# Forty dummy matmuls ahead of the first convolution, in a conv-and-MLP kernel on eight cores

## The chip, the cores and the metric

The kernel runs on the 8 cores of one Trainium2 chip. Each core computes one image of the batch, and the cores do not talk to each other. The metric is the device time in microseconds of the slowest core. Before the change the median of three runs is 85.96 us (85.22 to 86.05).

## The reference

For an image of 256 channels and 64 x 64 positions:

```
x = x + conv3x3(ln_c(x))        # ln_c: each position's 256 channels to mean 0, variance 1
                                # conv3x3: depthwise, all nine taps 1/9
t = x as 4096 tokens of 256
t = t + ffn(ln_t(t))            # ln_t: again a layer norm over the 256 channels
```

The `ffn` reads a few columns of each token: two 16-wide one-hot fields that are decoded to nibbles, a third one, and some operator flags. It runs two small three-layer MLPs of width 80 on them (one for "add", one for "sub"), chooses one result by the flags, rounds it to a digit, and adds a one-hot of that digit and a carry to some columns of its input. All else of the input passes through unchanged.

## The kernel before

**Layout.** The image lies with 128 partitions (64 rows times the parity of the column) and 32 slots (pairs of columns) of 256 channels. A second copy, `xin`, is shifted by one column and has 33 slots. With that, a 3 x 3 box sum over two slots (one "group", 512 columns of the matmul) is two matmuls with two 128 x 128 band matrices (`bandf` in f32 for groups 0 to 8, `band` in f16 with a high and a low part for groups 9 to 15). In the trace each f32 matmul shows as two MATMUL records with two LDWEIGHTS, so an f32 group has four of each.

**Stages.** `xin` comes in by five chunks of slots and the unshifted `x` by five others (`A_CHUNKS`, `B_CHUNKS`), all issued by SP at the start, in one order and without waits. For each `xin` chunk DVE takes the statistics (`x_statistics`, L423), ACT takes a square root (`in_root_of`, L880), DVE makes gain and shift (L457 to L486), and ACT, DVE and POOL normalise slots (`norm`, L891 and L258). PE then runs `convolve(gr)` (L1071 for f32, L1076 for f16) into one of two PSUM banks, and DVE adds the result to `x` (`add_convolution`, L433) and takes the output's statistics (L438). From there the features of a chunk are built on POOL (`operators`, `features`), transposed by PE (L1092), and run through the three layers of the MLPs on PE (L1107, L1118, L1127, L1137, L1142) with ACT's ReLU between. Digits and the one-hot are added by DVE and POOL, and SP stores halves of the chunks.

**Order.** Nothing plans the order at run time: every engine has one list of calls, written out by hand, and semaphores between the engines. Around the change it is this. PE's list begins with `convolve(0)` to `convolve(7)`. `convolve(gr)` waits for the normalised slots that it reads and, from group 2 on, until the bank that it writes has been read, that is until `add_convolution(gr - 2)` is done. DVE's list has, after the statistics of the third `xin` chunk, these calls in this order: `add_convolution(0)` (which waits for the first chunk of `x` to land and for group 0), `in_variance(2)` (L457), `in_root_inverse(2)` (L463), `add_convolution(1)`, `in_quotient(2)`, `x1_statistics(0)`, and so on. What stands behind a waiting call in DVE's list waits with it. The PSUM bank `BANK_Y`, which the change writes, is first used by `layer2_rest(0)`, long after.

Of the kernel before, what the change touches and what calls it, by code (L numbers as in the profile page):

```python
# [7 lines left out]
BF16 = mybir.dt.bfloat16  # L8
# [10 lines left out]
P = 2 * H  # L19
# [9 lines left out]
N_OUT = len(B_CHUNKS)  # L29
B_MAX = max(hi - lo for lo, hi in B_CHUNKS)  # L30


PIECES = ((0, 3),) + tuple((j, j + 2) for j in range(3, IN_SLOTS, 2))

# [49 lines left out]
BANK_CONV, BANK_FT, BANK_L1, BANK_L2, BANK_Y = 0, 2, 3, 5, 7  # L84
# [26 lines left out]
def split_of(slot):  # L111
    return next(i for i, (lo, hi) in enumerate(SPLITS) if lo <= slot < hi)
# [7 lines left out]
def build(nc, xin_d, x_d, weights_d, cst_d, band_d, bandf_d, out_d):  # L120
    with ExitStack() as ctx:
        def sb(name, shape, dt):
            return ctx.enter_context(nc.sbuf_tensor(name, shape, dt))

        def sem(name):
            return ctx.enter_context(nc.semaphore(name))
# [47 lines left out]
        val = sb("val", [P, SLOTS, NV], BF16)  # L174
        feat = sb("feat", [P, SLOTS, P], BF16)
        featT = sb("featT", [P, SLOTS * P], BF16)
        h1 = sb("h1", [P, QUADS, 512], F32)
        h2 = sb("h2", [P, QUADS, 512], F32)
        h2r = sb("h2r", [P, 512], F32)
# [9 lines left out]
        ps = ctx.enter_context(nc.psum_tensor("ps", [P, 8, 512], F32))  # L189
        ftp = ps[:, BANK_FT, :].bitcast(BF16)  # L190

        cst_loaded = sem("cst_loaded")
        w_loaded = sem("w_loaded")
        band_loaded = sem("band_loaded")
# [50 lines left out]
        def wait_normalised(eng, i):  # L245

            lo, hi = PIECES[i]
            eng.wait_ge(n_ready[i], hi - lo)
# [152 lines left out]
        def _(v):  # L401
# [3 lines left out]
            fc = Chain(v, feat_steps_v)  # L405
            in_st, out_st = Chain(v, in_stats), Chain(v, out_stats)

            v.memset(eps[:, 0:1], QUARTER * VAR_SCALE * EPS_IN).then_inc(eps_set, 1)
            v.memset(eps[:, 1:2], QUARTER * EPS_OUT).then_inc(eps_set, 1)

# [640 lines left out]
        @block.tensor  # L1051
        def _(pe):

            def convolve(gr):

                if gr == 0:
                    pe.wait_ge(bandf_loaded, 16)
                if gr == F32_GROUPS:
                    pe.wait_ge(band_loaded, 16)
                bank = ps[:, BANK_CONV + gr % 2, :].rearrange("p (w c) -> p w c", w=GROUP)  # L1060
                k = gr * GROUP
                if gr < F32_GROUPS:
                    wait_normalised(pe, gr)
                else:
                    pe.wait_ge(lo_ready[split_of(k + GROUP)], 1)
                    pe.wait_ge(lo_ready[split_of(k)], 1)
                if gr >= 2:
                    pe.wait_ge(x1_done, gr - 1)
                if gr < F32_GROUPS:
                    for i in range(2):  # L1070
                        ins = pe.matmul(bank, bandf[:, i, :], xin[:, k + i:k + i + GROUP, :], start=i == 0, stop=i == 1)  # L1071
                    ins.then_inc(conv_done, 1)
                    return
                k -= SPLIT_LO
                for n, (src, i) in enumerate(((nhi, 0), (nlo, 0), (nhi, 1), (nlo, 1))):
                    ins = pe.matmul(bank, band[:, i, :], src[:, k + i:k + i + GROUP, :], start=n == 0, stop=n == 3)  # L1076
                ins.then_inc(conv_done, 1)
# [69 lines left out]


            convolve(0)
            convolve(1)  # L1150
            convolve(2)
            convolve(3)
            convolve(4)
# [154 lines left out]
```

## Time and profile before

| | before |
|---|---|
| median of three runs | 85.96 us (85.22 to 86.05) |
| the profiled execution's own time | 85.57 us |
| span of its slowest core (3), first to last instruction | 83.8 us |
| spans of the eight cores | 81.9 to 83.8 us |
| PE busy, core 3 | 59.1 us, 71% of the span |
| DVE, ACT, POOL busy | 59.6, 57.3, 40.0 us |
| DMA, mean rate over the span | 161 GB/s |

The time holds 1.77 us that lie outside the slowest core's span (85.57 less 83.8). Times in the trace are counted from the first instruction of the core in question. PE is TensorE's matmuls, PEld its weight loads, DVE the vector engine, ACT the scalar engine, POOL GpSimd; L1071 is line 1071 of the kernel before.

### The profile page before, as it was taken

The page shows a single profiled execution, that of the slowest core. Times are in us where ns is not written, and L with a number is a line of the kernel's source. Part 1 is how long each engine was busy: PE and PEld are TensorE (multiplying, and loading weights), DVE is VectorE, ACT ScalarE, POOL GpSimd, SP SyncE. Part 2 cuts the span into 40 slices and gives each one's busy share as a digit, 9 for nine tenths or more (in the row PEclk, how much of TensorE's full clock was granted, in tenths as well). Part 3 has the DMA queues.
Part 4 walks back from the last instruction along what each step waited for, and adds up shares of the span by engine and source line. Part 5 has one row for each costly group of instructions (what it writes and reads, how often), then busy time and mean ns, then how long its engine had stood idle before and what let it go on. Part 6 is the DMA issues. An engine that isn't in the chain of part 4 may idle for free.

```text
span 83.8 us, 1251 instructions; the slowest of 8 cores (81.9 to 83.8 us)
## 1 busy us (share of the span) xinstructions
PE 59.1 (71%) x316; PEld 27.2 (32%) x316; DVE 59.6 (71%) x185; ACT 57.3 (68%) x121; POOL 40.0 (48%) x116
## 2 busy tenths in 40 slices
PE   0000003999948779969988899969999999999200
PEld 0000002344413142434435343336542553666100
DVE  0116890874998899999996799997999919610650
ACT  6001129240099699999997999969899986897400
POOL 7200001130000288974799526957826888538800
PEclk9999999999999999999999999999999999999965
DMA  0998999999999983000600000000000089999185
GB/s 10 241 182 266 332 283 322 316 303 339 354 340 347 314 309 135 2 0 4 183 4 8 0 0 4 0 0 0 0 0 0 12 255 286 285 281 270 43 227 168
DMA packets 10518, 13.45 MB, mean 161 GB/s; under 512 B 400, under 2 KB 8976, under 8 KB 9872
## 3 DMA queue, kind: packets, MB, share of 16 engines
q1 hardware_dynamic: 10512, 13.39, 52.7%
q8 instruction: 2, 0.03, 0.1%
q14 instruction: 4, 0.03, 0.1%
HBM read 9.19 MB, written 4.19 MB: 160 GB/s over the span
## 4 chain that ended last, share of the span: by engine, by line
PE 34%; DVE 21%; POOL 13%; DMA 11%; ACT 8%; issue 6%; SPq 2%; POOLq 0%; DVEq 0%
DMA consts<-cst 11%; PE ps L1118 10%; PE ps L1071 7%; ACT xin L891 5%; POOL feat L338 4%; DVE out_stat L438 4%; PE ps L1142 4%; PE ps L1137 3%; DVE x L433 3%; DVE in_stat L423 3%; PE ps L1127 3%; PE ps L1107 3%; PE ps L1076 2%; DVE g L531 2%; DVE nlo L272 1%
## 5 line engine op out<-in xcount | busy, mean ns | idle before, releaser
L1071 PE MATMUL ps<-xin,bandf 128*128 128x512 f32 x36 | 19.1, 678 | 16.3 <-ACT xin L891 15.3
L1118 PE MATMUL ps<-h,wsb 128*128 128x384 f32 (+2 forms) x40 | 17.2, 527 | 0.0
L423 DVE BATCH_NORM_STATS2 in_stat<-xin 128x6 f32<-128x512 f32 x17 | 11.1, 695 | 8.0 <-DMA xin<-xoff 7.9
L891 ACT ACTIVATE xin<-xin,norm_shift,norm_gain 128x256 f32<-128x256 f32 x25 | 13.2, 591 | 5.1 <-DVE norm_shift L486 5.1
L1071 PEld LDWEIGHTS ps<-xin,bandf 128*128 128x128 f32 x36 | 7.4, 217 | 26.5 <-issue 23.5
L907 ACT ACTIVATE x<-x,shift,gain 128x256 f32<-128x256 f32 x24 | 13.1, 598 | 0.0
L433 DVE TENSOR_TENSOR x<-ps,x 128x512 f32<-128x512 f32 x16 | 10.8, 677 | 3.0 <-PE ps L1076 1.3
L934 ACT ACTIVATE h<-ps 128x384 f32<-128x384 f32 (+2 forms) x20 | 10.3, 513 | 1.6 <-PE ps L1118 1.2
L438 DVE BATCH_NORM_STATS2 out_stat<-x 128x6 f32<-128x512 f32 x16 | 10.8, 691 | 0.0
L927 ACT ACTIVATE h<-ps 128x384 f32<-128x384 f32 (+2 forms) x20 | 9.4, 506 | 0.2
L295 POOL TENSOR_TENSOR ut<-x,out_stat 128x12 f32<-128x12 f32 (+2 forms) x5 | 1.5, 291 | 16.6 <-DVE shift L525 16.6
L880 ACT ACTIVATE in_root<-in_stat,eps 128x8 f32<-128x8 f32 (+2 forms) x5 | 1.5, 298 | 9.7 <-DVE in_stat L423 9.7
L1118 PEld LDWEIGHTS ps<-h,wsb 128*128 128x128 f32 x40 | 6.6, 190 | 4.4 <-issue 3.9
L553 DVE STREAM_TRANSPOSE yt<-ps 128x192 f32<-128x192 f32 (+2 forms) x5 | 1.9, 389 | 6.9 <-PE ps L1142 6.9
L338 POOL TENSOR_TENSOR feat<-val,msk 128x198 bf16<-128x198 bf16 (+2 forms) x10 | 6.3, 658 | 0.4
L769 POOL TENSOR_TENSOR w_rest<-wsb,w 128x256 f32<-128x256 f32 x1 | 0.7, 669 | 11.6 <-ACT w L864 11.6
L1107 PE MATMUL ps<-featT,w 128*128 128x192 bf16 (+2 forms) x40 | 5.7, 253 | 0.5 <-ACT featT L918 0.3
L1076 PE MATMUL ps<-nhi,band 128*128 128x512 f16 x14 | 5.3, 379 | 0.9 <-DVE x L433 0.9
L1076 PE MATMUL ps<-nlo,band 128*128 128x512 f16 x14 | 5.3, 379 | 0.0
L1107 PEld LDWEIGHTS ps<-featT,w 128*128 128x128 bf16 x40 | 3.2, 97 | 6.0 <-issue 2.2
L918 ACT ACTIVATE featT<-ps 128x768 bf16<-128x768 bf16 (+2 forms) x5 | 4.2, 847 | 0.7 <-PE ps L1092 0.7
L1142 PE MATMUL ps<-h,wsb 128*32 128x192 f32 (+2 forms) x80 | 4.5, 343 | 0.0
(86 smaller groups left out, 101.3 us busy)
## 6 DMA issues: line engine op xcount, KB each, us to landing
xin<-xoff SPq DMA_DIRECT2D x3, 1024.0 KB, 15.7
x<-x SPq DMA_DIRECT2D x2, 1024.0 KB, 20.5
out<-x SPq DMA_DIRECT2D x4, 512.0 KB, 4.2
x<-x SPq DMA_DIRECT2D x2, 768.0 KB, 18.9
out<-x SPq DMA_DIRECT2D x4, 384.0 KB, 2.9
xin<-xoff SPq DMA_DIRECT2D x1, 512.0 KB, 6.9
x<-x SPq DMA_DIRECT2D x1, 512.0 KB, 24.8
out<-x SPq DMA_DIRECT2D x2, 256.0 KB, 2.4
```

The costliest lines, as they stand in the source:

```text
L338: ins = eng.tensor_tensor(by_part[:, :, 0:PARTS, m * NV:(m + 1) * NV], over(val[:, lo:hi, :].unsqueeze(2), shape), over(mask, shape), ALU. ...
L423: in_st.count(v.bn_stats(in_stat[:, j:j + 2, :].rearrange("p w n -> p (w n)"), xin[:, j:j + 2, :].rearrange("p w c -> p c w")))
L433: v.tensor_tensor(cols, ps[:, BANK_CONV + gr % 2, :].rearrange("p (w c) -> p w c", w=GROUP), cols, ALU.add).then_inc(x1_done, 1)
L438: out_st.count(v.bn_stats(out_stat[:, gr * GROUP:(gr + 1) * GROUP, :].rearrange("p w n -> p (w n)"), x1[:, gr * GROUP:(gr + 1) * GROUP, :] ...
L891: eng.activation(xin[:, j, :], xin[:, j, :], ACT.Identity, bias=norm_shift[:, j:j + 1], scale=norm_gain[:, j:j + 1]).then_inc(n_ready[piec ...
L907: ins = eng.activation(x1[:, k, :], x1[:, k, :], ACT.Identity, bias=shift[:, k:k + 1], scale=gain[:, k:k + 1])
L927: act.activation(h1[:, q, 0:width_of(b)], ps[:, BANK_L1 + q % 2, 0:width_of(b)], ACT.Relu).then_inc(h1_ready, 1)
L934: act.activation(h2[:, q, 0:width_of(b)], ps[:, BANK_L2 + q % 2, 0:width_of(b)], ACT.Relu).then_inc(h2_ready, 1)
L1071: ins = pe.matmul(bank, bandf[:, i, :], xin[:, k + i:k + i + GROUP, :], start=i == 0, stop=i == 1)
L1076: ins = pe.matmul(bank, band[:, i, :], src[:, k + i:k + i + GROUP, :], start=n == 0, stop=n == 3)
L1107: ins = pe.matmul(ps[:, BANK_L1 + q % 2, m * half:(m + 1) * half], w1[:, m, :], featT[:, at:at + half], start=True, stop=True)
L1118: pe.matmul(ps[:, BANK_L2 + q % 2, 0:width_of(b)], w2[:, 0:MAIN], h1[:, q, 0:width_of(b)], start=True, stop=True).then_inc(l2_done, 1)
```

## The change

DVE's list gets a new first call that zeroes a tile of 128 x 512 bf16, and PE's list begins with a wait for it and 40 matmuls of the tile with itself into the bank `BANK_Y`. Nothing reads their result. No other call is changed or moved.

```diff
+WARM = 40
...
+        blank = sb("blank", [P, 512], BF16)
...
+        blank_set = sem("blank_set")
...
+            v.memset(blank[:, :], 0.0).then_inc(blank_set, 1)
             v.memset(eps[:, 0:1], QUARTER * VAR_SCALE * EPS_IN).then_inc(eps_set, 1)
             v.memset(eps[:, 1:2], QUARTER * EPS_OUT).then_inc(eps_set, 1)
...
         @block.tensor
         def _(pe):
 
+            pe.wait_ge(blank_set, 1)
+            for _ in range(WARM):
+                pe.matmul(ps[:, BANK_Y, :], blank[:, 0:P], blank[:, :], start=True, stop=True)
```

## Rows read from the trace of the kernel before

**Rows 1.** The page: the granted clock in tenths, 40 slices of 2.1 us.

```profile
PEclk9999999999999999999999999999999999999965
```

**Rows 2.** The cores: span from first to last instruction, mean granted clock.

```profile
core 3: 83.8 us, clock 0.980
core 4: 81.9 us, clock 0.992
core 6: 83.7 us, clock 0.981
```

**Rows 3.** The chain that ended last, core 3: start us, us, what.

```profile
14.03 6.13 PE ps L1071 x8
...
20.18 0.04 DVE x L433
...
55.59 0.62 PE ps L1092 x8
```

**Rows 4.** The timeline of PEld, core 3: start us, us, what.

```profile
17.57 0.34 PEld L1071 LDWEIGHTS ps<-xin,bandf 128*128 128x128 f32 x1 [0.52 <-issue]
18.43 0.34 PEld L1071 LDWEIGHTS ps<-xin,bandf 128*128 128x128 f32 x1 [0.52 <-issue]
19.12 0.19 PEld L1071 LDWEIGHTS ps<-xin,bandf 128*128 128x128 f32 x1 [0.36 <-issue]
19.55 0.19 PEld L1071 LDWEIGHTS ps<-xin,bandf 128*128 128x128 f32 x1 [0.24 <-issue]
```

**Rows 5.** The timeline of DVE, core 3, around the second `add_convolution`.

```profile
18.01 0.69 DVE L433 TENSOR_TENSOR x<-ps,x 128x512 f32<-128x512 f32 x1 [0.53 <-DMA x<-x]
...
18.82 0.19 DVE L463 RECIPROCAL in_quotient<-in_root 128x8 f32<-128x8 f32 x1
20.18 0.69 DVE L433 TENSOR_TENSOR x<-ps,x 128x512 f32<-128x512 f32 x1 [1.17 <-PE ps L1071]
```

**Rows 6.** The same on core 4.

```profile
18.14 0.20 DVE L463 RECIPROCAL in_quotient<-in_root 128x8 f32<-128x8 f32 x1
18.25 0.64 DVE L433 TENSOR_TENSOR x<-ps,x 128x512 f32<-128x512 f32 x1
```

**Rows 7.** The same on core 6: the first and the second add.

```profile
17.41 0.69 DVE L433 TENSOR_TENSOR x<-ps,x 128x512 f32<-128x512 f32 x1 [0.53 <-DMA x<-x]
...
19.91 0.69 DVE L433 TENSOR_TENSOR x<-ps,x 128x512 f32<-128x512 f32 x1 [1.50 <-PE ps L1071]
```

**Rows 8.** PEld on core 4 (first load, first fast one), then on core 6.

```profile
12.68 0.50 PEld L1071 LDWEIGHTS ps<-xin,bandf 128*128 128x128 f32 x2 [12.68 <-issue]
...
16.04 0.19 PEld L1071 LDWEIGHTS ps<-xin,bandf 128*128 128x128 f32 x1 [0.30 <-issue]
...
13.30 0.50 PEld L1071 LDWEIGHTS ps<-xin,bandf 128*128 128x128 f32 x2 [13.30 <-issue]
...
19.28 0.19 PEld L1071 LDWEIGHTS ps<-xin,bandf 128*128 128x128 f32 x1 [0.36 <-issue]
```

**Rows 9.** The first microseconds on core 3: ACT, POOL, DVE.

```profile
0.72 1.28 ACT L854 ACT_TABLE_LOAD   x1 [0.72 <-PEq L1283]
0.72 0.90 POOL L825 MEMSET feat<- 128x960 bf16 x1 [0.29 <-POOLq L1283]
...
0.80 0.06 DVE L408 MEMSET eps<- 128x1 f32 x1 [0.80 <-PEq L1283]
```

**Rows 10.** The timeline of PE, core 3: f16 matmuls of 512 columns; the last matmuls.

```profile
37.05 0.38 PE L1076 MATMUL ps<-nhi,band 128*128 128x512 f16 x1 [0.76 <-DVE x L433]
37.26 0.38 PE L1076 MATMUL ps<-nlo,band 128*128 128x512 f16 x1
...
77.43 0.65 PE L1142 MATMUL ps<-h,wsb 128*32 128x128 f32 x16
```

**Rows 11.** A stretch by its clock, core 3: busy us by engine, PEclk, DMA share, GB/s.

```profile
80.00:80.50 0.50, 0.00 (x0) 0.00 (x0) 0.43 (x3) 0.00 (x0) 0.00 (x0) 0.89 0.39 111
```

**Rows 12.** PE on core 4: what follows an idle stretch.

```profile
18.30 3.67 PE L1071 MATMUL ps<-xin,bandf 128*128 128x512 f32 x8 [0.38 <-DVE x L433]
```

## Prediction

> **What bounds the kernel now.** The page comes first: its row of the granted clock prints full speed in all but the last two of 40 slices, from a time on in which TensorE (PE) has not run at all [rows 1]. For the start that row can't be taken at its word, so the next view is the timeline of weight loads. PE works through equal f32 pieces there, one load and one 512-column matmul each, and on core 3 the loads start 0.86 us apart (17.57, 18.43) and, from 19.12 on, 0.43 us apart, while each load shrinks from 0.34 to 0.19 us [rows 4]. A factor of two between the same instructions is the ratio of TensorE's two levels (1.2 and 2.4 GHz): PE, idle until then, begins its convolutions at the lower level and is lifted to the upper at about 18.9 us. The moment differs by core: the first fast load comes 3.4 us after the first load on core 4 (12.68 to 16.04) and 6.0 us after it on core 6 (13.30 to 19.28) [rows 8].
>
> The chain of waits says where that lies on the path. It runs through the eight pieces of convolution groups 0 and 1 (14.03 to 20.15), then into DVE's second `add_convolution` at 20.18, then mostly along DVE and POOL until PE takes over at 55.59 [rows 3]. DVE's timeline shows the price: after the first add (18.01, held up by the landing of `x` and not by PE) and two short calls, DVE stands still for 1.17 us until group 1 is done [rows 5].
>
> The cores are the real evidence, because they had the change's effect in unequal doses. Core 4, lifted early, did not wait for group 1 at all: its second add starts at 18.25, right behind the reciprocal [rows 6]. Core 6, lifted late, starts it at 19.91 [rows 7]. Subtracting these starts from the spans [rows 2] gives 63.6 us on core 3 (83.8 less 20.18), 63.65 on core 4 and 63.8 on core 6. From the second add to the end the program is a rigid chain of about 63.7 us, wherever the add starts between 18.25 and 20.18. So a microsecond gained before this add is a microsecond off that core's span.
>
> **The change, part by part.**
>
> *The memset on DVE.* The nearest rows are DVE's own memset of one element per partition, 0.06 us, and POOL's of 960 bf16, 0.90 us [rows 9]; half of the latter's width gives an estimate of 0.5 us. It begins at 0.80 and delays the two `eps` memsets by 0.06 to 0.5 us. DVE's next call after them, the first statistics, waits for a DMA in any case, and ACT, which waits for `eps`, loads a table until 2.0 (0.72 + 1.28) [rows 9]. Those two cover it. Cost: nothing; without the cover, at most the 0.5 us. The first dummy can start between 0.9 and 1.4 us; I take 1.3.
>
> *The 40 dummies.* Each streams 512 columns of bf16. The nearest row is the f16 matmul of 512 columns with a fresh 128 x 128 weight load each: 0.21 us from one start to the next at the upper level [rows 10], so 0.43 at the lower, by the factor of [rows 4]. If zeros lift the clock as the convolutions did, the lower level lasts 3.4 to 6.0 us: 8 to 14 dummies. The other 32 to 26 take 6.9 to 5.6 us at 0.215. The block takes 10.3 to 11.6 us and ends between 11.6 and 12.9. If the lift never comes it takes 40 x 0.43 = 17.2 and ends at 18.5. I take the first, as the lift came in this way on each core read [rows 4, 8]. On core 3 the first convolution can't start before 14.03, when its slots are normalised [rows 3], so 1.1 to 2.4 us are left over; on core 4 it starts at 12.7 [rows 8], with at most 0.2 us of overlap, which the slack below covers.
>
> *Groups 0 and 1.* Eight pieces at 0.43 us are 3.4 us, and some 0.2 for the last to drain: done at 17.6 on core 3, not 20.15. A gain of 2.5 us on PE, but not on the path.
>
> *What is late next.* DVE's first add, which waits for the landing of `x` until 18.01 and whose DMA doesn't move. Behind it the short calls stand as before: the reciprocal begins at 18.82 [rows 5], and on core 4 the next add follows 0.11 us after the reciprocal's start [rows 6]. So the second add starts at 18.93 and not at 20.18: **1.25 us** gained on core 3. PE is done 1.3 us earlier than that, so a block of dummies that ends 1.3 us past 14.03 would still cost nothing. Groups 2 and 3 wait for the banks that the adds free, as they do on core 4, where eight pieces ran in 3.67 us after a wait for DVE [rows 12].
>
> *The sum.* Core 3: 18.93 + 63.65 = 82.6, against 83.8. Core 6, whose first add is released by the landing at 17.41 [rows 7], comes to 17.41 + 0.92 + 63.8 = 82.1; core 3 with its late landing stays the slowest. With the 1.77 us around the span (85.57 less 83.8) that is **84.3 us**, 1.25 less than the profiled 85.57. That execution was 0.4 us below the median of 85.96, so against the median the gain is 1.6 us (1.9%). I don't take the 0.4 off: the late cores of any run would be brought back to the same landing of `x`.
>
> The Trainium skill ("TensorE: Matmul & The Clock Gate", Part 1) speaks against a gain of this size: for modelling, it puts the penalty of the ramp below 1% of a typical kernel's span. By that figure the gain would be under 0.84 us and the time above 84.7. The trace differs, with 1.17 us of DVE's waiting in [rows 5], 1.4% of this short span, and the measured wait decides.
>
> **The rivals.**
>
> *The clock falls again before the convolution.* Between the dummies and 14.03 PE idles for up to 2.4 us. At the end of the trace the last matmuls stop at 78.08 (77.43 + 0.65) [rows 10], and in the half microsecond from 80.0 the clock averages 0.89 [rows 11], so it fell near 80.4, 2.3 us after PE went idle. That speaks for this rival: the gap is about as long. Against it: the gap reaches 2.3 us only where the lift came earliest, and after 0.38 us of waiting on core 4 the pace was still that of the upper level (eight pieces in 3.67 us) [rows 12]. Where it happens, the convolutions start at the lower level again, and the core gains somewhere between nothing and the full 1.25; the slowest of eight decides, so the time is 84.7 to 85.9. Chance 0.14. The Trainium skill ("TensorE: Matmul & The Clock Gate", HAM oscillation) describes waits between bursts of matmuls that bring the low clock back each time; the end of this trace agrees that idling lowers it, no row here shows it between two bursts, and by the rule the time would lie in this rival's bracket.
>
> *Zeros don't lift the clock: slower.* If a tile of zeros does not count as work, all 40 dummies run at 0.43 us and PE is not free before 18.5 instead of 14.03. Groups 0 and 1 then still take their 6.1 us at the old mixture, the second add starts near 24.65 instead of 20.18, and the time is 85.57 + 4.5 = 90.0. Decisive is the dummies' mean pace: with 14.03 less 1.3 to spend, it must stay under 0.32 us if nothing is lifted. No row shows a matmul of zeros, so nothing excludes it; for it speaks only that. Chance 0.08.
>
> *The gain is swallowed further on.* A later chunk of `x` or `xin` may land too late to be used 1.25 us earlier, or the eight cores, closer together, may crowd each other's stores. Against it stand the constant 63.6 to 63.8 us of three cores. Price: up to the whole gain, 84.9 to 85.6. Chance 0.06.
>
> **How the numbers follow.** The forecast has 0.72 and its own range is 83.6 to 84.9: the low end is a run in which no core's `x` lands later than about 17.4 (18.25 + 63.65 + 1.77 = 83.7), the high end one in which it lands 0.5 us later than on core 3. The first and third rivals reach to 85.9, the second lies at 90. The range of 83.6 to 85.6 leaves out the slow rival and the upper part of the other two. A change of 1% is about what a measurement of this kernel can tell from none: faster by that much means below 85.1. Faster: the forecast and a small part of the rivals, 0.74. Within 1%: the rest of the first and third, 0.17. Slower: 0.09, of which 0.08 is the slow rival.
>
> **What would show it.** In the trace of the changed kernel, 40 matmuls should begin near 1.3 us, with a step in their pace from 0.43 to 0.215 us and an end between 11.6 and 12.9. The first loads of L1071 should stand 0.43 us apart at once. DVE's second `add_convolution` should follow the reciprocal without a wait, at 18.2 to 19.0 on every core, and its first should still be released by the landing of `x`. The cores' spans should draw together, to within about 0.8 us, and each should still end 63.7 us after its second add. Loads 0.86 us apart at 14 would show the first rival, dummies that stay at 0.43 the second, and a new DMA wait on DVE after 20 us the third. The prediction is wrong if the second add moves as said and the end doesn't.

## Result and the profile after

The changed kernel takes 84.88 us (median of seven, 84.45 to 84.96) against 85.96 us before, a ratio of 0.989, with an interval of 0.986 to 0.992. It is faster by 1.1%, inside the range, and 0.6 us slower than the 84.3 that was forecast. Ratios here and below are taken against executions of the kernel before that ran beside the run, and leave out the executions of either kernel that fell in the slower state, so that a ratio need not be the quotient of two medians. The lines of the page that answer to [rows 1], with that of the dummies (L1061 of the changed kernel; its lines stand 5 further down at L433, 10 at L1071):

```profile
span 83.2 us, 1332 instructions; the slowest of 8 cores (81.9 to 83.2 us)
PE   4999972999948599969988899969999999999200
PEclk9999999659999999999999999999999999999975
L1061 PE MATMUL ps<-blank 128*128 128x512 bf16 x40 | 10.7, 436 | 1.2 <-DVE blank L412 1.2
```

PE is busy from the first slice, and mostly idle in the seventh. The row of the clock has a dip that was not there before: 6 and 5 tenths in the eighth and ninth slices, about 14.5 to 18.7 us. It comes after the dummies, and while groups 0 and 1 run. The view of the cores shows whose it is (span, mean granted clock):

```profile
core 1: 83.1 us, clock 0.962
core 3: 82.2 us, clock 0.990
core 4: 82.4 us, clock 0.984
core 5: 83.2 us, clock 0.961
```

Cores 1 and 5 have the lowest mean clock and the two longest spans; the other six lie between 81.9 and 82.4. Before, the eight lay between 81.9 and 83.8 [rows 2]. The dummies themselves, on core 5, by stretches of that line alone (stretch, its length, PE busy with count, PEld, clock, DMA share, GB/s):

```profile
1.18:5.02 3.84, 3.84 (x10) 1.36 (x11) 1.00 0.92 155
5.02:11.87 6.85, 6.84 (x32) 2.90 (x30) 1.00 0.90 268
```

Some 9 or 10 matmuls of zeros in the first 3.84 us, 0.43 us each, and then the rest at about 0.22: zeros lift the clock as real data do. (The column of the clock again reads 1.00 ahead of its first recorded change.) What happens next differs by core. PE's timeline on core 5, and then the whole core in the two stretches around the dip (stretch, its length, busy time of PE, PEld, DVE, ACT and POOL, clock, DMA share, GB/s):

```profile
1.18 10.69 PE L1061 MATMUL ps<-blank 128*128 128x512 bf16 x40 [1.18 <-DVE blank L412]
14.13 8.80 PE L1081 MATMUL ps<-xin,bandf 128*128 128x512 f32 x16 [2.26 <-ACT xin L896]
```

```profile
12.00:15.30 3.30, 1.17 (x3) 0.68 (x4) 1.07 (x5) 3.20 (x8) 0.67 (x1) 0.99 1.03 327
15.30:18.70 3.40, 3.40 (x5) 1.35 (x4) 3.15 (x7) 1.02 (x3) 0.40 (x1) 0.50 0.98 346
```

The dummies end at 11.87, PE idles for 2.26 us until the slots of group 0 are normalised, begins at the upper level, and at 15.3 the granted clock falls to 0.50, which is 1.2 GHz, for 3.4 us. At that level a piece takes twice as long, and the eight pieces of groups 0 and 1 take 5.4 us (14.13 to 19.50) instead of the 3.7 of core 3. The loads show it on core 3 (no dip) and on core 5, as in [rows 4]:

```profile
14.00 0.19 PEld L1081 LDWEIGHTS ps<-xin,bandf 128*128 128x128 f32 x1 [0.24 <-issue]
14.43 0.19 PEld L1081 LDWEIGHTS ps<-xin,bandf 128*128 128x128 f32 x1 [0.24 <-issue]
```

```profile
15.06 0.19 PEld L1081 LDWEIGHTS ps<-xin,bandf 128*128 128x128 f32 x1 [0.24 <-issue]
15.71 0.34 PEld L1081 LDWEIGHTS ps<-xin,bandf 128*128 128x128 f32 x1 [0.46 <-issue]
16.56 0.34 PEld L1081 LDWEIGHTS ps<-xin,bandf 128*128 128x128 f32 x1 [0.52 <-issue]
```

And DVE around the second add, to be laid beside [rows 5], first on core 3 and then on core 5:

```profile
17.75 0.69 DVE L438 TENSOR_TENSOR x<-ps,x 128x512 f32<-128x512 f32 x1 [0.71 <-DMA x<-x]
18.43 0.20 DVE L468 RECIPROCAL in_quotient<-in_root 128x8 f32<-128x8 f32 x1
18.55 0.64 DVE L438 TENSOR_TENSOR x<-ps,x 128x512 f32<-128x512 f32 x1
```

```profile
17.61 0.69 DVE L438 TENSOR_TENSOR x<-ps,x 128x512 f32<-128x512 f32 x1
18.29 0.20 DVE L468 RECIPROCAL in_quotient<-in_root 128x8 f32<-128x8 f32 x1
19.53 0.69 DVE L438 TENSOR_TENSOR x<-ps,x 128x512 f32<-128x512 f32 x1 [1.05 <-PE ps L1081]
```

On core 3 the forecast's mechanism is there in full: the first add waits for `x`, the second follows the reciprocal by 0.12 us, at 18.55 instead of 20.18, and the span is 1.6 us shorter (0.26 us of it because `x` landed earlier, the first add starting at 17.75 instead of 18.01). On core 5 the wait for PE is still 1.05 us long, because groups 0 and 1 took 1.7 us more than on core 3. From the second add to the end it is 63.7 us on both (82.2 less 18.55; 83.2 less 19.53), as in the kernel before. So the slowest core of this execution is set by the first rival, at 83.2, and the others would have set 82.4, which with the 1.8 us around the span is 84.2.

### The profile page after: what moved, and what is told of

The parts are those of the page before. It is cut to its first block, busy times and chain, and to the rows that moved or that the text cites. A ratio compares the mean times of both kernels' runs of the same rounds, so it can differ in the third digit from the quotient of the medians.

```text
span 83.2 us, 1332 instructions; the slowest of 8 cores (81.9 to 83.2 us)
## 1 busy us (share of the span) xinstructions
PE 69.0 (83%) x356; PEld 31.1 (37%) x356; DVE 59.6 (72%) x186; ACT 57.3 (69%) x121; POOL 40.0 (48%) x116
## 4 chain that ended last, share of the span: by engine, by line
PE 34%; DVE 21%; POOL 13%; DMA 11%; ACT 8%; issue 6%; SPq 3%; POOLq 0%; DVEq 0%
DMA consts<-cst 11%; PE ps L1128 10%; PE ps L1081 6%; ACT xin L896 5%; POOL feat L342 4%; DVE out_stat L443 4%; PE ps L1152 4%; PE ps L1147 3%; DVE x L438 3%; DVE in_stat L428 3%; PE ps L1137 3%; PE ps L1117 3%; PE ps L1086 2%; DVE g L536 2%; DVE nlo L276 1%
## 5 line engine op out<-in xcount | busy, mean ns | idle before, releaser
L1081 PE MATMUL ps<-xin,bandf 128*128 128x512 f32 x36 | 18.4, 656 | 4.6 <-ACT xin L896 3.6
L1061 PE MATMUL ps<-blank 128*128 128x512 bf16 x40 | 10.7, 436 | 1.2 <-DVE blank L412 1.2
L1061 PEld LDWEIGHTS ps<-blank 128*128 128x128 bf16 x40 | 4.3, 109 | 7.1 <-issue 2.5
L774 POOL TENSOR_TENSOR w_rest<-wsb,w 128x256 f32<-128x256 f32 x1 | 0.7, 669 | 11.7 <-ACT w L869 11.7
## 6 DMA issues: line engine op xcount, KB each, us to landing
x<-x SPq DMA_DIRECT2D x2, 768.0 KB, 18.4
```

The source lines that it names most:

```text
L1061: pe.matmul(ps[:, BANK_Y, :], blank[:, 0:P], blank[:, :], start=True, stop=True)
```

## Experiments

Three theories stood against each other. **A**: what counts is the level of the clock while groups 0 and 1 run, and a fall in the gap takes the gain back on some cores. **B**: the fall costs nothing; the slowest core is one whose `x` lands late. **C**: the gain comes from PE having run at all, or from the changed list, and not from the clock. Beside these runs the kernel before took 85.3 to 85.4 us and not 85.96, so it is the ratios that can be compared with the result, not the times.

**The change again, and 48 dummies.** The first run is the changed kernel as it is.

> The changed kernel once more, beside the three runs below on one chip. Theory A (the gain is the clock's level at the first convolution, and on a core that idles some 2.2 us after the dummies the clock falls again at 15.3 us and the core loses most of its gain): 84.9 us, with one to three cores whose second add_convolution starts after 19.2 and whose trace shows a granted clock of 0.5 for some microseconds from about 15 us. Theory B (the clock's fall costs nothing, the slowest core is slow because its x lands late): also 84.9, but the slowest core is one without a fall. Theory C (the gain comes from PE having run at all, not from the clock): 84.9, with or without falls.

Measured: 84.24 us, ratio 0.987 (0.983 to 0.991). Its trace shows no fall on any core; the gaps after the dummies were 0.1 to 1.8 us, the second adds at 18.0 to 18.7, the spans 81.8 to 82.4. All three theories had said 84.9. So falls are not in every execution; without one the slowest core ends at 82.4, near the 82.6 that the forecast gave it.

```diff
-WARM = 40
+WARM = 48
```

> 48 dummies instead of 40. At 0.215 us each the block ends 1.7 us later, at 13.4 to 14.6, so at most 0.7 us of idling is left before the first convolution. Theory A: no core's clock falls before the last matmul, every second add starts between 17.8 and 19.0, and the time is 84.3 us (84.0 to 84.5), 0.6 less than with 40. Theory B: no change against 40, 84.9. Theory C: 84.9.

Measured: 83.95 us, ratio 0.984 (0.981 to 0.987). PE's timeline on core 7, where the block ends earliest:

```profile
1.18 11.84 PE L1061 MATMUL ps<-blank 128*128 128x512 bf16 x48 [1.18 <-DVE blank L412]
13.00 3.67 PE L1081 MATMUL ps<-xin,bandf 128*128 128x512 f32 x8
```

The convolution follows without idling, no core's clock falls, and every second add lies between 17.6 and 18.2, as A says or a little before. But the intervals of 40 and 48 overlap, so the 0.29 us between them (A had said 0.6) are not shown by this pair.

**20 dummies**, and later 32, to widen the gap.

```diff
-WARM = 40
+WARM = 20
```

> 20 dummies instead of 40. The block ends 4.3 us earlier, at 7.4 to 8.5, and PE idles for 5 us or more before the first convolution. Theory A: the clock has fallen again by 14 us on most cores or falls soon after, the loads of the convolution stand 0.86 us apart for some microseconds, and the time is that of the kernel before, 85.6 to 86.1. Theory B: as A, since it denies only the cost of the fall in the gap. Theory C: 84.9, as with 40.

Measured: 85.58 us, ratio 1.002 (0.999 to 1.005): the whole gain is gone, although half of the dummies still run. PE on core 1, and the core's stretch after the fall at 12.73 us:

```profile
1.18 6.81 PE L1061 MATMUL ps<-blank 128*128 128x512 bf16 x20 [1.18 <-DVE blank L412]
13.80 9.97 PE L1081 MATMUL ps<-xin,bandf 128*128 128x512 f32 x16 [5.81 <-ACT xin L896]
```

```profile
12.80:19.50 6.70, 5.70 (x7) 2.52 (x8) 3.38 (x7) 3.17 (x8) 1.33 (x2) 0.50 1.01 334
```

The clock was lifted (at 5.9 us on this core), fell during the 5.81 us of idling, and the seven pieces of the convolution in this stretch ran at the lower level. All eight cores show a fall between 10.7 and 13.6 us. This rules C out: PE had run, the list was changed, and nothing was gained.

**Eight gated dummies** behind the forty.

```diff
                 pe.matmul(ps[:, BANK_Y, :], blank[:, 0:P], blank[:, :], start=True, stop=True)
+            pe.wait_ge(consts_ready, 1)
+            for _ in range(8):
+                pe.matmul(ps[:, BANK_Y, :], blank[:, 0:P], blank[:, :], start=True, stop=True)
```

> 40 dummies as before, then a wait for ACT's converted constants (consts_ready, about 11.5 to 12.3 us) and 8 more dummies, so that the last ones run while ACT normalises the slots of group 0 and end before the first convolution can start. Theory A: no fall of the clock, the first convolution starts when it did (12.7 to 14.1), the time is 84.3 us (84.0 to 84.5). Theory B: 84.9. Theory C: 84.9. If 48 dummies in one block cost something by running into the first convolution, this run is faster than that one by it; I expect less than 0.2 us.

Measured: 84.10 us, ratio 0.987 (0.983 to 0.990), no fall on any core, second adds at 17.6 to 18.5. It removes the falls as 48 in one block do and is not measurably better or worse than either. The new wait held nothing back: on all eight cores the second block follows the first without idling (from 11.75 us on core 0), and the convolution follows the second. So this is in effect 48 in one block once more, and the expectation that the last dummies would end before the convolution could start is not tested.

**32 dummies.**

```diff
-WARM = 40
+WARM = 32
```

> 32 dummies, a dose between 20 and 40. The block ends 1.7 us earlier than with 40, at 9.9 to 11.1, and PE idles for 1.6 to 4.1 us before the first convolution. Theory A (what counts is the clock's level while groups 0 and 1 run, and the gap lets it fall): at least four of eight cores show a fall of the granted clock to 0.5 between 11 and 16 us, the cores that idle longest among them; their second add_convolution starts at 18.8 to 20, that of the others before 18.8; the slowest core decides, so about 0.6% faster than before (0.4 to 1.2% less time). Theory B (a fall costs nothing): cores with and without a fall start their second add alike, and the time is that of 40 and 48 dummies, 1.3 to 1.6% faster.

Measured: 84.57 us, ratio 0.991 (0.988 to 0.994), in the bracket of A and not in that of B. But A missed on the cores: three show a fall (0, 2 and 6), not four or more, and idling alone doesn't say which. (In the four executions of this run 2 to 5 cores have a mean clock under 0.975, which marks a fall, as is shown further down.) PE on core 4 (no fall) and on core 6 (fall at 14.51):

```profile
13.03 3.67 PE L1081 MATMUL ps<-xin,bandf 128*128 128x512 f32 x8 [3.15 <-ACT xin L896]
```

```profile
13.45 8.80 PE L1081 MATMUL ps<-xin,bandf 128*128 128x512 f32 x16 [3.68 <-ACT xin L896]
```

Core 4 idled for 3.15 us and still ran its eight pieces at the upper level, while core 2 fell after 2.57. Nor does every fall cost something. On core 0 it came early, at 13.11, and was over by 16.52; DVE was not kept waiting by PE there:

```profile
18.14 0.69 DVE L438 TENSOR_TENSOR x<-ps,x 128x512 f32<-128x512 f32 x1 [0.68 <-DMA x<-x]
18.93 0.64 DVE L438 TENSOR_TENSOR x<-ps,x 128x512 f32<-128x512 f32 x1
```

On core 6 it lasted until 17.92, and DVE waited 0.59 us for PE and began the second add at 18.85. So for the early falls B is right, for the late ones A.

**60 dummies**, into the convolution.

```diff
-WARM = 40
+WARM = 60
```

> 60 dummies: the block ends 4.3 us later than with 40, at 15.9 to 17.1, past the point at which group 0 could start (12.7 to 14.1). This tests the slack of 1.3 us and the price of overrunning it. Theory A with the rigid chain: groups 0 and 1 run at once at the upper level for 3.6 us, the second add starts at 19.5 to 20.7, every core's span is that start plus 63.7 us, the slowest 84.0 to 84.4; time 85.8 to 86.1 or 0.5 to 1.0% slower than before on the chip used. Theory C (PE having run earlier is the gain in itself): 1.3% faster, as with 40.

Measured: 86.01 us, ratio 1.008 (1.005 to 1.010), slower than before. DVE on core 5, the slowest (84.0):

```profile
18.54 0.69 DVE L438 TENSOR_TENSOR x<-ps,x 128x512 f32<-128x512 f32 x1 [1.95 <-PE ps L1081]
20.19 0.69 DVE L438 TENSOR_TENSOR x<-ps,x 128x512 f32<-128x512 f32 x1 [0.77 <-PE ps L1081]
```

The dummies end at 16.7 there, both adds wait for PE, and the span is the second add plus 63.8. The rigid chain holds for delays as for gains: the eight second adds of this run lie at 19.25 to 20.19 and the spans at 83.0 to 84.0.

**48 again, and DVE's list reordered.**

> 48 dummies once more, as the base of the next run. Theory A: no fall on any core before the last matmul, every first add_convolution released by DVE's own statistics or by the landing of x, ratio to before 0.984 (0.981 to 0.988).

Measured: 84.14 us, ratio 0.988 (0.984 to 0.991), at the upper end of what was given. There is no fall, and every first add waits for `x`.

```diff
-            add_convolution(0)
             in_variance(2)
             in_root_inverse(2)
+            add_convolution(0)
             add_convolution(1)
```

> 48 dummies, and in DVE's list in_variance(2) and in_root_inverse(2) moved ahead of add_convolution(0). The forecast says that with the clock up what is late next is the landing of x, for which DVE waits up to 0.9 us ahead of the first add. If so, the two calls (0.3 us together) go into that wait on the cores that have it, the second add starts 0.6 us after the first instead of 0.8 to 1.1, and the time falls by 0.2 to 0.3 us against 48 dummies alone. The rival: the reciprocal waits for ACT's square root, which comes 0.3 us after the last statistics, so the first add is delayed on cores whose x is there already; then no change against 48 alone, or 0.1 us slower.

Measured: 84.35 us, ratio 0.988 (0.986 to 0.991): no gain over 48 alone. DVE on core 0:

```profile
17.48 0.17 DVE L462 TENSOR_SCALAR in_var<-in_stat 128x8 f32<-128x8 f32 x1
17.82 0.20 DVE L468 RECIPROCAL in_quotient<-in_root 128x8 f32<-128x8 f32 x1 [0.16 <-ACT in_root L885]
17.94 1.25 DVE L438 TENSOR_TENSOR x<-ps,x 128x512 f32<-128x512 f32 x2
```

The two adds now run back to back, but the reciprocal waits 0.16 us for ACT's square root ahead of them, and on this core the first add no longer waits for anything else: the rival's case. On core 4 the first add still waited 0.30 us for `x`. The traces say where the gain went. Over the eight cores the second add starts at 17.95 us on average, against 18.19 with the old order, so it did come 0.24 us earlier. But the third add starts at 20.15 against 20.21, and the spans are 81.9 on average in both. On seven of the eight cores DVE is now done with all before it and starts it as soon as PE's group 2 ends (at 20.69 on core 0); with the old order it stood idle for that on no core. PE and DVE on core 0:

```profile
18.73 3.67 PE L1081 MATMUL ps<-xin,bandf 128*128 128x512 f32 x8 [1.42 <-DVE x L438]
```

```profile
20.47 0.18 DVE L486 RECIPROCAL norm_gain<-in_sd 128x8 f32<-128x8 f32 x1
20.73 0.69 DVE L438 TENSOR_TENSOR x<-ps,x 128x512 f32<-128x512 f32 x1
```

Group 2, which the third add needs, waits for the bank that the first add frees, and the first add came no earlier (17.30 on average, against 17.23). So most of a gain between the first and the second add is lost at the third.

**The memset without matmuls, and ones instead of zeros.**

```diff
-WARM = 40
+WARM = 0
```

> The zeroed tile, its memset on DVE and PE's wait for it stay, the 40 matmuls go. The forecast costs the memset at nothing, covered by ACT's table load and DVE's wait for its first data. Theory A: the time of the kernel before, ratio 1.000 (0.997 to 1.003), groups 0 and 1 start at the lower level, loads 0.86 us apart. Theory C (what helps is that PE is woken early, or the changed list itself): faster by about 1.3%, as with the matmuls.

Measured: 85.27 us, ratio 1.002 (0.998 to 1.007). The memset and the wait cost nothing that can be measured, and bring nothing.

```diff
-            v.memset(blank[:, :], 0.0).then_inc(blank_set, 1)
+            v.memset(blank[:, :], 1.0).then_inc(blank_set, 1)
```

> The tile is filled with 1.0 instead of 0.0, 40 matmuls as in the change. Theory A: what is multiplied makes no difference, the clock is lifted 2.5 to 6 us after the first dummy as with zeros, ratio 0.987 (0.983 to 0.991). The rival: products that are not zero are treated differently, and either lift the clock earlier or pull it below the upper level later in the kernel; then the lift stands outside 3.7 to 7.3 us or the pace of later matmuls changes.

Measured: 84.22 us, ratio 0.989 (0.985 to 0.993), lifts at 5.1 to 7.3 us, no fall: as with zeros. The memset took 0.48 us here and the first dummy began at 1.44, so the lift came 3.6 to 5.8 us after it, against 3.5 to 5.7 in the run of the result.

**40 and 48 side by side.**

> 40 dummies against 48 once more, side by side, since the intervals of the first pair overlap. Theory A: falls of the clock in the gap on some of the eight cores in most executions, the median 84.3 to 84.9, 0.2 to 0.6 us above that of 48. Theory B (the slowest core is set by the landing of x alone): within 0.1 us of 48.

> 48 dummies beside the 40 of the other run. Theory A: no fall on any core, the median 84.0 to 84.2, ratio to before 0.983 to 0.987, 0.2 to 0.6 us below 40. Theory B: within 0.1 us of 40.

Measured: 84.32 us and 0.988 (0.983 to 0.992) with 40, 84.25 us and 0.987 (0.983 to 0.991) with 48. Within 0.1 us, the number that B gave. No core of either trace shows a fall, but the timed executions with 40 have them, as A said: in four of the six, one core has a mean clock of 0.957 to 0.960, and it is the slowest core each time (84.17, 84.47 and 84.72 us, and 85.36 in the fourth, which the ratio leaves out; 83.90 and 83.96 in the two without). With 48 no core is under 0.975, and the times are 84.06 to 84.75 us all the same. The slowest core of the trace with 48 (5, at 83.0) had its clock up and a late `x`:

```profile
18.43 0.69 DVE L438 TENSOR_TENSOR x<-ps,x 128x512 f32<-128x512 f32 x1 [1.01 <-DMA x<-x]
19.23 0.64 DVE L438 TENSOR_TENSOR x<-ps,x 128x512 f32<-128x512 f32 x1
```

So the landing of `x` alone can put a core where a fall puts it. The ratios with 40 and 48 (0.987 and 0.984 in the first pair, 0.988 and 0.987 in the second) lie inside each other's intervals. That 48 is the better kernel is not shown.

## Why the prediction was right, and where it was not

**What bounds the start: right.** The wait of 1.17 us for group 1 [rows 5] was the clock's doing. Twenty dummies, whose lift was lost again, gave nothing back (1.002); dummies that reach up to the convolution gave 1.2 to 1.6%.

**The rigid chain: right, for this order of DVE's calls.** In the kernel before it is 63.6 to 63.8 us on all eight cores, not only on the three that were read. From the second add to the end it is 63.6 to 64.1 us on 96 cores of twelve traces (the changed kernel and all experiments but the reordered one), with second adds from 17.55 to 20.37. Microseconds before this add count one for one, in both directions, but for up to 0.4 us that some cores give back behind it. In the reordered run it is 63.7 to 64.4 us: there the first add and PE's group 2 set the third, and the 0.24 us by which the second came earlier are not in the spans.

**The memset and the dummies: right.** The memset took 0.27 us (I had bounded it by 0.06 and 0.5), the first dummy began at 1.18 (taken: 1.3), and the 40 took 10.5 to 11.6 us and ended at 11.7 to 12.8 (forecast: 11.6 to 12.9). They lifted the clock at 4.7 to 6.9 us, so the slow rival, 90.0 us at a chance of 0.08, did not come.

**What is late next: right on the cores without a fall.** There the first add is released by the landing of `x` or by DVE's own statistics, and the second follows at 17.8 to 18.8, in the stretch that was given (18.2 to 19.0) or before. The prediction had said this of every core, and spans within about 0.8 us of each other; two cores missed it, and the spans lie 1.3 us apart.

**The size of the gain: missed, by the first rival.** The working was done for one core and then read as the slowest's. The likeliest case was one in which no core's clock falls, at 0.72, with 84.3 us; the fall had 0.14 and 84.7 to 85.9. That 84.88 lies inside the range is owed to the width of the range, not to the likeliest case. The profiled execution was the rival: two of eight cores, second adds at 19.46 and 19.53 instead of near 18.4, the time in the rival's bracket.

Two steps of the rival's own working were off. The convolutions did not start at the lower level; they began at the upper and the clock fell 1.1 and 1.3 us later. And the gap was not longest where the lift came earliest: cores 2 and 4, lifted first (4.72 us), idled for 1.84 and 1.30 us and kept their clock, while cores 1 and 5, whose slots were normalised last, idled for 2.16 and 2.26.

How often it happens can be read from the mean clocks: in the traces no core without a fall is under 0.975, so a lower value marks a fall (a core at 0.975 or above may hide one). In the seven timed executions of the change, 13 of 56 cores have a mean clock of 0.957 to 0.962, as the two cores of the trace with a fall have; six of the seven executions hold at least one of them, and in those six one of them is the slowest core. The seventh took 84.92 us without such a core; it has no trace, so what held it up is not shown. The term that was mis-sized is therefore the chance of the fall, and the reason is in the prediction's own sentence that the slowest of eight decides: a core's chance of 13 in 56 becomes six executions in seven. In the three later runs with 40 matmuls (zeros twice, ones once) none of the 24 cores in the traces shows a fall, but of the 176 cores in all their executions 7 have a mean clock of 0.957 to 0.966, in 7 of 22 executions, and each is the slowest of its execution. Why the fall was so much more frequent in the first set of executions stays open.

**The baseline.** I let the gain against the median be 1.6 us, by bringing every execution to one landing of `x`. It was 1.08 in the result and 1.0 to 1.4 with 40 or 48 dummies in the later runs. That these took 84.0 to 84.3 us, like the 84.3 that was forecast, does not bear the 1.6 out, as they started from 85.3 to 85.4. Apart from the falls, late landings such as 18.43 above are the reason that the runs show: the slowest of eight is then set by them.

**The page on the ramp.** The Trainium skill ("TensorE: Matmul & The Clock Gate", Part 1) puts the ramp below 1% of a typical kernel's span, from which the estimate was a time above 84.7. The 84.88 lies there, but it is a gain of 1.1% by the ratio, and the interval of that, 0.8 to 1.4%, leaves open on which side of 1% it is. With 48 dummies one pair gave 1.3 to 1.9%, which is above the figure; this span is a short one.

## What to carry to other kernels

Where the slowest of several cores sets the time and the cores differ, their differences are an experiment already made: subtract the suspected event from the span on each, and a constant rest says that the event is on the path one for one. Dummy matmuls ahead of late data pay in full only if they reach close to the first real matmul, and they may overrun it by no more than the slack of the next stage: here 20 gave nothing, 32 gave 0.9%, 40 to 48 gave 1.1 to 1.6%, 60 cost 0.8%. An event with a modest chance on one core is likely on one of eight, and that one then sets the time. And a gain on one stretch of a path lasts only to the next call that waits for something else, as the reordered list showed.

## What the runs showed of the hardware

- A gap's length alone does not say whether the clock falls. With 32 dummies one core fell in a gap of 2.57 us and another did not in one of 3.15; in the trace of the result, with 40, the cores that idled 2.16 and 2.26 us fell and none that idled up to 1.84 did; with 20, all fell, in gaps of 5.0 to 7.0 us. The fall can come when the real matmuls already run: at 15.26 us on core 5, 1.1 us after the convolution had begun.
- In the traces a fall lasted 3.4 us on the six cores whose convolution had begun before it or began within 0.5 us, and 6.8 us on seven of the eight cores with 20 dummies, where the convolution began 0.8 to 3.3 us after the fall.
- Tiles of zeros and of ones lift the clock alike (3.5 to 5.7 us after the first dummy in the run of the result, 3.6 to 5.8 us with ones).
- The row of the granted clock reads full speed until its first recorded change: the pace of like instructions tells the level before it. Once PE runs early the row begins early too, and its later dips can be trusted: 0.50 stands where the loads on core 5 are 0.85 us apart.
